# Selective scan block on eight cores: state 0's exponentials before the next chunk's input projection, and chunk loads issued by GpSimd

## The chip, the cores and the metric

The kernel runs on one Trainium2 chip, as one program on 8 of its cores. Each core computes one whole sequence by itself (cores 4 to 7 repeat the sequences of cores 0 to 3); there is no traffic between cores by design. The metric is device time in microseconds of the slowest core, from one launch. The engines are called TensorE (PE), VectorE (DVE), ScalarE (ACT), GpSimd (POOL) and SyncE (SP, which only issues DMAs).

## The reference, cut to what matters

For each of 4 sequences of 4096 tokens and 1024 channels, in fp32:

```python
xn = layernorm(x)
xr = xn @ W_in.T + b_in                    # 1024 -> 4096
xi, res = split(xr, 2)                     # 2048 each
xi = silu(causal_depthwise_conv(xi, 4))
proj = xi @ W_x.T + b_x                    # 2048 -> 2048 + 16 + 16
delta = softplus(proj[..., :2048]); B = proj[..., 2048:2064]; C = proj[..., 2064:]
dA  = exp(delta[..., None] * -exp(A_log))  # 2048 channels x 16 states
dBx = delta[..., None] * B * xi[..., None]
h = dA * h + dBx;  y = sum_n(h * C)        # in order of time
y = (y + xi * D) * silu(res)
s = y @ W_out.T + b_out
g = silu(xn @ ternary(W_ffn).T * alpha + bias)
out = x + s * g
```

## The kernel before, in words

The work of a core has three parts. The first reads `x` once and keeps mean and variance of every token. The second, most of the time, walks over 16 chunks of 256 tokens (`NC2`, `TP`). The third walks over 8 chunks of 512 tokens with the output product, the gate and the residual. The change is in the second part only, but for two waits.

In the second part channels lie on the partitions, 16 tiles of 128 (`DT_I`), and tokens along the free dimension. For a chunk j these steps follow one another:

- Input projection (`emit_p1_tensor`, `emit_p1_evacs`, `emit_winloads`): TensorE transposes the normalized `x` in four groups through two PSUM banks, ScalarE evacuates them (line 456), then TensorE does 64 weight tiles (line 433), eight output groups of eight tiles. GpSimd loads the weights into the two buffers `wino` (in the profile `p_wo`, line 397). ScalarE evacuates each output group, the first half to `xi` (line 470), the second through Silu to DRAM (line 484, `sres_s`).
- Convolution (`emit_conv`, VectorE, line 553), and Silu (`emit_silu`, ScalarE, line 515), stored to DRAM as `xi_s`.
- x projection: SyncE loads `xi_s` back as `p_xi`, 16 DMAs (line 637), and the weights `wx`, 32 DMAs into two buffers (line 651); TensorE multiplies in two groups (line 784), of twelve output tiles and of five. ScalarE's softplus (`emit_sp`, from line 713 on) follows each group.
- VectorE finishes softplus into `p_del` (line 848), forms `p_dtx` (line 856) and sets `p_y` (line 865). The latter waits for the stores of the chunk before from `p_y`.
- The scan, state by state, n = 0 to 15. ScalarE issues two DMAs that spread the rows of B and C over all partitions (`p_bcb`, lines 593 and 597, two buffers that alternate) and computes `p_da`, 16 exponentials (line 605, `emit_dA_part`). There is one buffer `p_da`, so the exponentials of state n follow the scans of state n-1 in steps of four tiles. VectorE (`emit_scan_n`) does for each four tiles a product (line 803), four scans (line 810), a product (line 818) and a sum (line 823).
- After state 15 VectorE multiplies by silu(res) (line 886); SyncE stores `v_s` (line 675).

The chunks overlap, and every engine runs its own queue in the written order. An iteration j of the loop from line 615 on writes ScalarE's queue as: exponentials of chunk j-1 for states 0 to 7, Silu of chunk j, states 8 to 11, first softplus of chunk j, states 12 and 13, second softplus, states 14 and 15, evacuations of the input projection of chunk j+1. VectorE's queue has for chunk j: softplus, `p_dtx`, `p_y`, states 0 to 7, convolution of chunk j+1, normalization of `x` of chunk j+2, states 8 to 15, the product with `p_srs`. SyncE's queue has: `p_x` of chunk j+1 (line 355), `p_xi`, `wx`, the store of `bc_s`, the loads of `p_srs` and the stores of `v_s` of chunk j-1. GpSimd's has the input projection's weights alone.

Waits are on counting semaphores with numbers worked out when the program is built: `cs` counts ScalarE's exponentials and softplus, `cv` VectorE's scan work, `cq` ScalarE's evacuations and Silus, `ck` and `ct` TensorE, names with q DMAs. `da_off` gives the place of a state's exponentials in the count of `cs`.

## Time and profile before

| | us |
|---|---|
| median of 2 runs | 13839.68 (13806.02 to 13873.34) |
| the profiled execution | 13555.67 |
| its span, slowest core (core 0) | 13554.1 |
| spans of the eight cores | 13318.9 to 13554.1 |
| busy: TensorE, VectorE, ScalarE, GpSimd | 5971.6, 7594.8, 2743.8, 585.9 |

All durations below come from the one profiled execution. Its span is the time from the first to the last instruction of the slowest core; all but 1.6 us of the execution's own time lie inside it. The page's groups give for each kind of instruction the busy time and the idle time that the engine had just before it, with what ended that idle time. VectorE is busy 56% of the span and no engine more, so waits decide, and the order of events in one chunk has to be read from the timeline.

### The profile page before, as it was taken

The numbers are of one execution on the slowest core, as the hardware profiler recorded it, in microseconds if no ns is written. First come the engines' busy times: TensorE is split into PE (matmuls) and PEld (weight loads), VectorE is DVE, ScalarE is ACT, GpSimd is POOL, SyncE is SP. The second block draws the span as 40 slices with busy tenths as digits, with TensorE's granted clock in tenths as the row PEclk, the third lists the DMA queues.
The fourth block names the chain that finished last, engine by engine and source line by source line (L and its number), as shares of the span: only waits on it lengthen the run. The fifth ranks groups of instructions, "written<-read, shape, count | busy, mean of one in ns | idle before, by whom it ended". The sixth has DMA issues, their size and how long they took to land.

```text
span 13554.1 us, 82637 instructions; the slowest of 8 cores (13318.9 to 13554.1 us)
## 1 busy us (share of the span) xinstructions
PE 5971.6 (44%) x21004; PEld 4147.0 (31%) x21004; DVE 7594.8 (56%) x10669; ACT 2743.8 (20%) x6342; POOL 585.9 (4%) x1073
## 2 busy tenths in 40 slices
PE   4634434343525261616161616162525230578787
PEld 3423333332324141414040505141414120233333
DVE  1138484848483948485757666666757589310100
ACT  1113131212122222222222222221212132000000
POOL 1000101010101010000000000000000000000000
PEclk9877777676768675858585858586867665788898
DMA  3322222222213131313131313131313120222221
GB/s 108 107 58 73 74 71 75 70 76 66 81 59 88 55 89 49 92 45 97 40 102 43 101 35 107 37 105 38 106 42 99 43 83 10 70 92 76 84 84 62
DMA packets 478991, 979.42 MB, mean 72 GB/s; under 512 B 61091, under 2 KB 291059, under 8 KB 478518
## 3 DMA queue, kind: packets, MB, share of 16 engines
q1 hardware_dynamic: 246150, 562.68, 12.8%
q0 software_dynamic: 84912, 277.17, 7.3%
q10 hardware_dynamic: 147456, 134.28, 4.4%
q8 instruction: 172, 2.82, 0.1%
q14 instruction: 301, 2.47, 0.1%
HBM read 855.93 MB, written 117.96 MB: 72 GB/s over the span
## 4 chain that ended last, share of the span: by engine, by line
DVE 38%; PE 32%; DMA 16%; issue 6%; ACT 5%; SPq 2%; ACTq 1%; DVEq 1%; POOLq 0%; POOL 0%
DVE p_h L810 14%; PE pb L433 11%; DMA p_wo<-w_in_t 11%; PE pb L784 10%; PE pb L1075 7%; DVE p_dz L803 7%; DVE p_dz L818 6%; DVE p_y L823 6%; PE pb L1083 3%; DVE p_cv L553 2%; DMA wx<-w_x_t 2%; SPq L637 1%; DMA p_x<-x 1%; DMA p_bcb<-bc_s 1%; ACT p_s L484 1%
## 5 line engine op out<-in xcount | busy, mean ns | idle before, releaser
L784 PE MATMUL pb<-p_xi,wx 128*128 128x256 f32 (+1 forms) x8704 | 2069.9, 395 | 4637.8 <-DMA wx<-w_x_t 3898.9
L784 PEld LDWEIGHTS pb<-p_xi,wx 128*128 128x128 f32 (+1 forms) x8704 | 1624.5, 192 | 5082.2 <-issue 4867.9
L803 DVE TENSOR_TENSOR p_dz<-p_dtx,p_bcb 128x1024 f32<-128x1024 f32 x1024 | 1254.7, 1225 | 3117.7 <-DMA p_bcb<-bc_s 2031.1
L433 PE MATMUL pb<-p_xnf,p_wo 128*128 128x256 f32 x8192 | 2316.3, 440 | 1148.3 <-DMA p_wo<-w_in_t 918.2
L810 DVE TENSOR_TENSOR_SCAN p_h<-p_da,hstate,p_dz 128x256 f32<-128x256 f32 x4096 | 2741.6, 732 | 109.1 <-DVE p_dz L803 3.7
L605 ACT ACTIVATE p_da<-p_del,ca 128x256 f32<-128x256 f32 x4096 | 1725.4, 496 | 3879.3 <-DVE p_h L810 3878.4
L433 PEld LDWEIGHTS pb<-p_xnf,p_wo 128*128 128x128 f32 x8192 | 1740.0, 221 | 1724.5 <-issue 1452.0
L823 DVE TENSOR_TENSOR p_y<-p_y,p_dz 128x1024 f32<-128x1024 f32 x1024 | 1254.4, 1225 | 110.3 <-DVE p_dz L818 4.6
L818 DVE TENSOR_TENSOR p_dz<-p_h,p_bcb 128x1024 f32<-128x1024 f32 x1024 | 1254.8, 1225 | 109.1 <-DVE p_h L810 3.2
L397 POOL DMA_DIRECT2D p_wo<-w_in_t x1024 | 561.6, 549 | 9844.8 <-PE pb L433 9804.5
L1075 PE MATMUL pb<-p_v,wo 128*128 128x512 f32 x2048 | 897.7, 602 | 21.5 <-DMA wo<-w_out_t 21.5
L1134 DVE TENSOR_TENSOR p_s<-p_s,p_g 128x512 f32<-128x512 f32 x64 | 39.2, 686 | 1469.7 <-ACT p_g L1125 1469.7
L1075 PEld LDWEIGHTS pb<-p_v,wo 128*128 128x128 f32 x2048 | 395.4, 194 | 519.3 <-issue 519.3
L1083 PE MATMUL pb<-p_xnf,wt 128*128 128x512 f32 x1024 | 463.2, 616 | 50.0 <-ACT p_s L1119 50.0
L484 ACT ACTIVATE p_s<-pb,cbires 128x256 f32<-128x256 f32 x256 | 107.2, 470 | 1640.0 <-PE pb L433 1576.3
L470 ACT ACTIVATE p_xi<-pb,cbixi 128x256 f32<-128x256 f32 x256 | 100.2, 475 | 1651.8 <-PE pb L433 1651.8
L553 DVE SCALAR_TENSOR_TENSOR p_cv<-p_xi,cwconv,p_cv 128x256 f32<-128x256 f32 x768 | 337.9, 481 | 41.1 <-DVE p_cv L553 0.9
L419 PE MATMUL pb<-iden_sb,p_x 128*128 128x128 f32 x256 | 49.4, 356 | 617.1 <-ACT p_xnf L456 612.9
L1083 PEld LDWEIGHTS pb<-p_xnf,wt 128*128 128x128 f32 x1024 | 202.4, 199 | 310.8 <-issue 310.8
L1119 ACT ACT_TABLE_LOAD x8 | 10.3, 1283 | 1321.7 <-PE pb L1075 1321.7
L959 PE MATMUL pb<-ones_col,p_red 128*1 128x1 f32 x2 | 0.2, 164 | 585.4 <-DVE p_red L951 585.4
L419 PEld LDWEIGHTS pb<-iden_sb,p_x 128*128 128x128 f32 x256 | 39.6, 185 | 626.8 <-issue 626.8
(89 smaller groups left out, 1915.2 us busy)
## 6 DMA issues: line engine op xcount, KB each, us to landing
p_wo<-w_in_t POOLq DMA_DIRECT2D x1056, 256.0 KB, 3.1
wx<-w_x_t SPq DMA_DIRECT2D x256, 768.0 KB, 4.3
wx<-w_x_t SPq DMA_DIRECT2D x256, 272.0 KB, 2.7
p_x<-x SPq DMA_DIRECT2D x128, 512.0 KB, 6.6
p_bcb<-bc_s ACTq DMA_DIRECT2D x512, 128.0 KB, 4.1
wo<-w_out_t SPq DMA_DIRECT2D x128, 512.0 KB, 3.4
sres_s<-p_s ACTq DMA_DIRECT2D x256, 128.0 KB, 3.0
xi_s<-p_s ACTq DMA_DIRECT2D x256, 128.0 KB, 1.7
```

The source lines that it names most:

```text
L397: p.inc(g.dma_start(out=wino[k % 2][:], in_=winT_d[k * 128:(k + 1) * 128, og * 512:(og + 1) * 512]), f"qwi{k % 2}", 16)
L433: li = t.matmul(pb[6 + oi // 2][:, (oi % 2) * TC1:(oi % 2 + 1) * TC1], wino[k % 2][:, oi * 128:(oi + 1) * 128], xnf[:, k, :], start=(k == ...
L484: li = s.activation(out=stg2[par][:, (oo % 2) * TC1:(oo % 2 + 1) * TC1], in_=bank[:, half:half + TC1], func=AF.Silu, bias=cbires[:, oo:oo ...
L553: li = v.scalar_tensor_tensor(out=cvs2[cg % 2][:, (t_ % 2) * TC1:(t_ % 2 + 1) * TC1], in0=xi[:, t_, k:k + TC1], scalar=cwconv[:, t_ * 4 + ...
L605: li = s.activation(out=da[:, t_i * TP:(t_i + 1) * TP], in_=sdel[jj % 2][:, t_i * TP:(t_i + 1) * TP], func=AF.Exp, scale=ca[:, t_i * NS + ...
L784: li = t.matmul(dst, wxb[k % 2][:, lc:lc + w], xi2[:, k * TP:(k + 1) * TP], start=st_, stop=sp_)
L803: li = v.tensor_tensor(out=dz[:], in0=sdtx[:, tp_ * TP:(tp_ + 4) * TP], in1=bap_b, op=ALU.mult)
L810: li = v.tensor_tensor_scan(out=h_all[:, (t_i % 8) * TP:(t_i % 8 + 1) * TP], data0=da[:, t_i * TP:(t_i + 1) * TP], data1=dz[:, (t_i - tp_) ...
L818: li = v.tensor_tensor(out=dz[:], in0=h_all[:, (tp_ % 8) * TP:(tp_ % 8 + 4) * TP], in1=bap_c, op=ALU.mult)
L823: li = v.tensor_tensor(out=sy_[:, tp_ * TP:(tp_ + 4) * TP], in0=sy_[:, tp_ * TP:(tp_ + 4) * TP], in1=dz[:], op=ALU.add)
L1075: li = t.matmul(pb[o][:, 0:TC], wob[k % 2][:, o * 128:(o + 1) * 128], vv[:, k * TC:(k + 1) * TC], start=(k == 0), stop=(k == DT_I - 1))
L1083: li = t.matmul(pb[o][:, 0:TC], wt[k][:, o * 128:(o + 1) * 128], xnf3[:, k * TC:(k + 1) * TC], start=(k == 0), stop=(k == DT_M - 1))
```

## The change

On ScalarE the exponentials of state 0 of a chunk are taken out of the part that follows the evacuations of the next chunk's input projection, and put ahead of those evacuations. The counts of `cs` that others wait for are moved by 16 to fit, and the exponentials of state 0 get a wait for the scans of state 15 of the chunk before, which read the same buffer. The loads of `p_x` and of `p_xi` go from SyncE's queue to GpSimd's, `p_xi` with a semaphore of its own (`qi`).

```diff
@@ emit_x1_load
-                @blk.sync
+                @blk.gpsimd
@@ da_off
-                if jj == NC2 - 1:
-                    return 16 * n
-                return 16 * n + (0 if n < 12 else 3 if n < 14 else 6)
+                if n == 0:
+                    return -16
+                return 16 * (n - 1) + (0 if jj == NC2 - 1 or n < 12
+                                       else 3 if n < 14 else 6)
@@ emit_dA_part
                         p.wait(s, "qbs", qbs_jj)
+                        p.edge(s, "cs")
...
+                            elif prevcv is not None:
+                                p.wait(s, "cv", prevcv + 5 + 16 * 15 + 4 * (t_i // 4) + 2)
@@ the loop over j: loads of p_xi
-                @blk.sync
+                @blk.gpsimd
                 def _(sy, j=j, prev=prev):
...
-                              "qs", 16)
-                qs_xi2 = p.c["qs"]
+                              "qi", 16)
+                qs_xi2 = p.c["qi"]
@@ store of bc_s
-                    p.wait(sy, "cs", csb + (230 if j >= 1 else 6))
+                    p.wait(sy, "cs", csb + (214 if j >= 1 else 6))
@@ exponentials
-                    emit_dA_part(j - 1, list(range(0, 8)), daB, prev[3],
+                    emit_dA_part(j - 1, list(range(1, 8)), daB, prev[3],
                                  prev_qbs, prevcv_prev)
...
                     emit_dA_part(j - 1, [14, 15], daB, prev[3], prev_qbs,
                                  prevcv_prev)
                 qb_j = (p.c["qb0"], p.c["qb1"])
+                emit_dA_part(j, [0], csb + (22 if j == 0 else 262), cvb, qbs_j,
+                             prev[3] if prev is not None else None)
@@ TensorE, x projection
-                            p.wait(t, "qs", qs_xi2)
+                            p.wait(t, "qi", qs_xi2)
...
-                                p.wait(t, "cs", prev[2] + (228 if j >= 2 else 4))
+                                p.wait(t, "cs", prev[2] + (212 if j >= 2 else 4))
...
-                            p.wait(t, "cs", csb + (193 if j >= 1 else 1))
+                            p.wait(t, "cs", csb + (177 if j >= 1 else 1))
@@ VectorE
-                        spb = csb + (192 if j >= 1 else 0)
+                        spb = csb + (176 if j >= 1 else 0)
@@ last chunk
-                    emit_dA_part(j, list(range(NS)), csb + (6 if j == 0 else 262),
+                    emit_dA_part(j, list(range(1, NS)), csb + (22 if j == 0 else 262),
                                  cvb, qbs_j, prevcv_prev)
```

ScalarE's queue before, in one iteration of the loop, from the exponentials of states 14 and 15 of chunk j-1 to the first evacuations of the input projection of chunk j+1:

```order
L593 DMA p_bcb<-bc_s 128x256 [waits cv]
L597 DMA p_bcb<-bc_s 128x256
L605 ACTIVATE p_da<-p_del,ca 128x256 [waits cs,cv] x16
L593 DMA p_bcb<-bc_s 128x256 [waits cv]
L597 DMA p_bcb<-bc_s 128x256
L605 ACTIVATE p_da<-p_del,ca 128x256 [waits cs,cv] x16
L450 UNCONDITIONAL_BRANCH
L456 ACTIVATE p_xnf<-pb 128x4x128 [waits ck] x4
L470 ACTIVATE p_xi<-pb,cbixi 128x256 [waits ck,cp]
```

The same place now, where lines have moved on by four at most:

```order
L609 ACTIVATE p_da<-p_del,ca 128x256 [waits cs,cv] x16
L595 DMA p_bcb<-bc_s 128x256 [waits cv]
L599 DMA p_bcb<-bc_s 128x256
L609 ACTIVATE p_da<-p_del,ca 128x256 [waits cs,cv] x16
L582 UNCONDITIONAL_BRANCH
L595 DMA p_bcb<-bc_s 128x256 [waits cv,qbs,cs]
L599 DMA p_bcb<-bc_s 128x256
L609 ACTIVATE p_da<-p_del,ca 128x256 [waits cv] x16
L450 UNCONDITIONAL_BRANCH
L456 ACTIVATE p_xnf<-pb 128x4x128 [waits ck] x4
L470 ACTIVATE p_xi<-pb,cbixi 128x256 [waits ck,cp]
```

Between the exponentials of state 15 of chunk j-1 and the evacuations now stand the two DMAs and 16 exponentials of state 0 of chunk j; the first of them waits for `cv`, VectorE's count.

GpSimd's queue, where + marks what it has in addition now; `p_wo` are the weights of the input projection of a chunk, `p_x` the tokens of the chunk after it:

```order
 L387 UNCONDITIONAL_BRANCH
 L397 DMA p_wo<-w_in_t 128x512 [waits ck] x64
+L348 UNCONDITIONAL_BRANCH
+L355 DMA p_x<-x 128x1024 [waits ck]
+L355 DMA p_x<-x 128x1024
+L628 UNCONDITIONAL_BRANCH
+L641 DMA p_xi<-xi_s 128x256 [waits cv,ct,qt0,qt1]
+L641 DMA p_xi<-xi_s 128x256 x15
 L387 UNCONDITIONAL_BRANCH
 L397 DMA p_wo<-w_in_t 128x512 [waits ck] x64
```

The first two weight loads of a projection, which had nothing ahead of them, now stand behind the loads of `p_xi` and their wait for the stores of `xi_s`.

SyncE's queue before, in one iteration:

```order
L355 DMA p_x<-x 128x1024 [waits ck]
L355 DMA p_x<-x 128x1024
L624 UNCONDITIONAL_BRANCH
L637 DMA p_xi<-xi_s 128x256 [waits cv,ct,qt0,qt1]
L637 DMA p_xi<-xi_s 128x256 x15
L644 UNCONDITIONAL_BRANCH
L651 DMA wx<-w_x_t 128x1536 [waits ct] x16
L651 DMA wx<-w_x_t 128x544 [waits ct] x16
```

And now, from the stores of `v_s` of one iteration to the `wx` loads of the next:

```order
L673 DMA p_srs<-sres_s 128x256 [waits cv,qt0,qt1]
L673 DMA p_srs<-sres_s 128x256 x15
L679 DMA v_s<-p_y 128x256 x16
L648 UNCONDITIONAL_BRANCH
L655 DMA wx<-w_x_t 128x1536 [waits ct] x16
L655 DMA wx<-w_x_t 128x544 [waits ct] x16
```

The first `wx` loads of a chunk follow the stores of `v_s` directly, with only TensorE's count `ct` to wait for.

## Rows read from the trace of the kernel before

**Rows 1.** The page: its first line, and one group of its part 5.
```profile
span 13554.1 us, 82637 instructions; the slowest of 8 cores (13318.9 to 13554.1 us)
...
L803 DVE TENSOR_TENSOR p_dz<-p_dtx,p_bcb 128x1024 f32<-128x1024 f32 x1024 | 1254.7, 1225 | 3117.7 <-DMA p_bcb<-bc_s 2031.1
```

**Rows 2.** Waits of VectorE: us in total, times, longest.
```profile
DVE p_dz L803 <- DMA p_bcb<-bc_s: 2031.1, 24, 223.8
...
DVE p_dz L803 <- ACT p_da L605: 900.7, 28, 180.1
```

**Rows 3.** Timeline of ScalarE, one projection: start, us, what [idle before <-releaser].
```profile
6253.82 1.71 ACT L605 ACTIVATE p_da<-p_del,ca 128x256 f32<-128x256 f32 x4 [5.14 <-DVE p_h L810]
6255.54 1.28 ACT L456 ACT_TABLE_LOAD   x1
6256.83 1.09 ACT L456 ACTIVATE p_xnf<-pb 128x512 f32<-128x512 f32 x2
...
6283.99 1.57 ACT L470 ACTIVATE p_xi<-pb,cbixi 128x256 f32<-128x256 f32 x4 [23.78 <-PE pb L433]
6317.44 1.57 ACT L470 ACTIVATE p_xi<-pb,cbixi 128x256 f32<-128x256 f32 x4 [31.89 <-PE pb L433]
...
6473.72 0.84 ACT L484 ACTIVATE p_s<-pb,cbires 128x256 f32<-128x256 f32 x2 [24.45 <-PE pb L433]
...
6477.52 0.33 ACTq L593 DMA_DIRECT2D p_bcb<-bc_s  x1
```

**Rows 4.** Timeline of VectorE around the same projection, and once in chunk 13.
```profile
6173.92 1.23 DVE L803 TENSOR_TENSOR p_dz<-p_dtx,p_bcb 128x1024 f32<-128x1024 f32 x1 [12.32 <-ACT p_da L605]
...
6229.11 1.22 DVE L803 TENSOR_TENSOR p_dz<-p_dtx,p_bcb 128x1024 f32<-128x1024 f32 x1 [0.24 <-DVE hstate L828]
...
6256.71 1.23 DVE L803 TENSOR_TENSOR p_dz<-p_dtx,p_bcb 128x1024 f32<-128x1024 f32 x1 [0.24 <-DVE hstate L828]
...
6299.69 1.43 DVE L856 TENSOR_TENSOR p_dtx<-p_del,p_xi 128x256 f32<-128x256 f32 x4
6310.81 4.29 DVE L865 TENSOR_SCALAR p_y<-p_xi,cdv 128x256 f32<-128x256 f32 x16 [9.69 <-DMA v_s<-p_y]
6486.98 1.22 DVE L803 TENSOR_TENSOR p_dz<-p_dtx,p_bcb 128x1024 f32<-128x1024 f32 x1 [171.87 <-DMA p_bcb<-bc_s]
...
10335.75 1.23 DVE L803 TENSOR_TENSOR p_dz<-p_dtx,p_bcb 128x1024 f32<-128x1024 f32 x1 [9.82 <-ACT p_da L605]
```

**Rows 5.** The chain that ended last, from Silu to the x projection: start, us, what.
```profile
6740.66 1.71 DMA xi_s<-p_s
...
6757.78 6.41 DMA wx<-w_x_t
...
6764.32 2.04 PE pb L784 x4
```

**Rows 6.** Timeline of SyncE, beside the projection and before the x projection.
```profile
6289.92 7.47 SPq L669 DMA_DIRECT2D p_srs<-sres_s  x16
6297.43 8.36 SPq L675 DMA_DIRECT2D v_s<-p_y  x16
6305.89 0.89 SPq L355 DMA_DIRECT2D p_x<-x  x2
...
6742.44 15.23 SPq L637 DMA_DIRECT2D p_xi<-xi_s  x16
```

**Rows 7.** Timeline of GpSimd, at the program's start and at the projection's end.
```profile
8.01 0.53 POOL L117 DMA_DIRECT2D hmask<-halo_mask  x1
...
6474.12 0.54 POOL L397 DMA_DIRECT2D p_wo<-w_in_t  x1 [5.17 <-PE pb L433]
6477.35 0.54 POOL L397 DMA_DIRECT2D p_wo<-w_in_t  x1 [2.69 <-issue]
```

**Rows 8.** Timeline of ScalarE and of VectorE before the projection of chunk 1.
```profile
646.22 1.09 ACT L456 ACTIVATE p_xnf<-pb 128x512 f32<-128x512 f32 x2
...
646.55 1.43 DVE L856 TENSOR_TENSOR p_dtx<-p_del,p_xi 128x256 f32<-128x256 f32 x4
```

More of the change, by code:

```diff
@@ L32, in __init__ @@
         self.c = {}
-        for name in ("qs", "qg", "ct", "cv", "cs", "qw0", "qw1", "qt0", "qt1", "qb0", "qb1", "qbs", "qr", "qv", "cp", "ck", "cq", "qwi0", "qwi1", "qx"):
+        for name in ("qs", "qg", "ct", "cv", "cs", "qw0", "qw1", "qt0", "qt1", "qb0", "qb1", "qbs", "qr", "qv", "cp", "ck", "cq", "qwi0", "qwi1", "qx", "qi"):
             self.s[name] = es.enter_context(nc.semaphore(name))
@@ L793, in build_nc @@
                     emit_p1_tensor(j + 1, ckT)
-                daB2 = csb + (6 if j == 0 else 262)
+                daB2 = csb + (22 if j == 0 else 262)
                 def emit_scan_n(v, j, n, qb_j, daB2):
@@ L936, in _ @@
                 p.wait(sy, "qx", p.c["qx"])
+                p.wait(sy, "qi", p.c["qi"])
                 for k in range(DT_M):
@@ L1183, in _ @@
             p.wait(g, "qx", p.c["qx"])
+            p.wait(g, "qi", p.c["qi"])
     return nc
```

## The prediction, made before the changed kernel was run

> **What bounds the kernel now.** I read the page's span and its groups first, then VectorE's waits, then one chunk in the timelines of ScalarE and VectorE, then the chain of waits where the next chunk's projection begins. The span is 13554.1 us, and the dearest work on VectorE stands next to 3117.7 us of idle time before line 803 [rows 1]. VectorE's waits say who ends it: 2031.1 us end with a DMA of `p_bcb`, 900.7 us with ScalarE's `p_da` [rows 2]. Neither is slow in itself. The timeline shows why: ScalarE runs its queue in order, and the first exponentials of a chunk stand behind all evacuations of the next chunk's input projection.
>
> Take chunk 8 (the 16 chunks are built alike but for the first and the last). ScalarE issues the last exponentials of state 15 of chunk 7 at 6253.82, loads the table for Identity, and begins to evacuate the transposes for the input projection of chunk 9 at 6256.83; the last group of four evacuations begins at 6473.72, and only then, at 6477.52, does it ask for `p_bcb` of state 0 of chunk 8 [rows 3]. VectorE meanwhile runs state 15, the product with `p_srs`, softplus and `p_dtx`, and starts `p_y` at 6310.81; after that it is idle 171.87 us until 6486.98 [rows 4]. During those 172 us TensorE and ScalarE do the input projection. So one chunk is a ring: input projection (some 220 us), states 0 to 7, convolution, states 8 to 14, then the next input projection. State 15 and what follows it on VectorE lie beside the projection and cost nothing today.
>
> **Step A, the evacuations wait for VectorE (slower).** The change puts the exponentials of state 0 ahead of the evacuations. They read `p_del` after softplus, so ScalarE now waits for VectorE's last `p_dtx`, with all evacuations queued behind it, and TensorE waits for those evacuations: it can do two of four transpose groups and no more. The last `p_dtx` group starts at 6299.69 and takes 1.43, so it ends at 6301.1 [rows 4]. Sixteen exponentials at 1.71/4 = 0.43 us are 6.8 us, and the Identity table 1.28 [rows 3]: the first evacuation starts at about 6309.3 in place of 6256.83, 52.5 us later. The new DMA of `p_bcb` on ScalarE's queue waits for state 14, long done by then, and no exponential waits for its landing. The wait for the store of `p_bc` is met as well.
>
> **Step B, state 0 goes into the shadow (faster).** VectorE starts state 0 once `p_y` is written, at 6315, and ends it at 6343, while the projection runs. The first state after the projection is then state 1. A state takes 6256.71 - 6229.11 = 27.6 us [rows 4]. A and B together: 52.5 - 27.6 = +24.9 us a chunk. State 15 and softplus were covered by the projection; now they are on the ring, and that cover was worth more than the one state that takes their place. The input projections of chunks 2 to 15 follow this pattern: 14 x 24.9 = +349 us.
>
> The projection of chunk 1 has no state 15 before it. There evacuation began at 646.22, and the last `p_dtx` ends at 646.55 + 1.43 = 648.0 [rows 8]; with table, exponentials and table (1.28 + 6.8 + 1.28) it begins at 657.4, 11.2 us later, minus 27.6: -16 us. Chunk 15 has no projection after it and changes by nothing.
>
> **Step C, `p_xi` and `p_x` leave SyncE's queue (faster).** Before, SyncE issued 16 loads of `p_xi` in 15.23 us and only then the weights `wx`, whose 6.41 us TensorE had to wait for; from the last store of `xi_s` to the first matmul it is 6764.32 - 6740.66 = 23.7 us [rows 5, 6]. Now the first two `wx` loads depend on nothing and lie ready. GpSimd issues a load in 0.53 us [rows 7], so 16 take 8.5, if the DMA engines keep up; SyncE's 15.23 for the same count says that they may not. The gain is between nothing (GpSimd no better, landing of `p_xi` in place of that of `wx`) and 6.4 + 6.7 = 13.1. I take 5, near the `wx` load alone less the landing of the last `p_xi`. On the ring this counts only where VectorE waits for softplus on ScalarE, before state 12: 12.32 us in chunk 7, 9.82 in chunk 13 [rows 4]; I count 12.3. That is also the most that can be got. Fifteen chunks: 15 x -5 = -75 us, bounds 0 and -185.
>
> The Trainium skill, SBUF — State Buffer, "SBUF: two separate sides", says that a DMA issued from GpSimd can be starved of descriptors while VectorE runs an operation in a two-port mode. That speaks against moving `p_xi` to GpSimd, which now issues beside state 8. By it Step C would be a loss, and it is the fourth rival below.
>
> **Step D, less traffic under the projection (faster).** The second of the eight output groups of the projection took 6317.44 - 6283.99 = 33.5 us, the six after it (6473.72 - 6317.44)/6 = 26.0 each [rows 3]. In the slow one SyncE issued 16 loads of `p_srs`, 16 stores of `v_s` and two loads of `p_x`, from 6289.92 to 6306.8 [rows 6]. The first two batches now come before the projection starts (6309), and `p_x` goes to GpSimd behind the projection's own weights. The two `wx` loads, 768 KB each, take `p_x`'s place. I take 6 of the 7.5 us; bounds 0 and 9: 14 x -6 = -84 us.
>
> **Step E, the `p_bcb` after the projection (nothing).** It was asked for at 6477.52 and let VectorE go at 6486.98, 9.5 us [rows 3, 4], beside two weight prefetches on GpSimd at 6474.12 and 6477.35 [rows 7]. These move behind `p_xi`; two loads of `p_x` of 512 KB take their place, a little earlier. I take 0. It can gain no more than 5.6, since table and four exponentials end at about 6481.4, and I bound the loss by the 7.5 us that such loads cost in Step D: 15 times, -84 to +111.
>
> **Sum.** 349 - 16 - 75 - 84 + 0 = +174 us on the profiled execution's 13555.67: 13730 us, a factor of 1.0128. The two runs shown have a median of 13839.68 and lie 2.1% above that execution; the factor on the median gives 14017 us.
>
> **Rivals.**
> First, the shadow is free. If the evacuations were held back by less than 27.6 us, the change would gain; with no delay it is 15 x -27.6 = -414, and -75 of Step C: 13839.68 x (1 - 489/13555.67) = 13340. For it speaks that VectorE's idle 171.87 us could hold six states. Against it: ScalarE's order is fixed, and state 15 and softplus take VectorE from 6256.71 to 6301.1 before the first exponential can start. 5%.
> Second, the small gains at their best: the stall before state 12 goes whole (-185), Step D gives 9 (-126), Step E 5.6 (-84): 349 - 16 - 395 = -62, so 13777, and 13897 half way between that and the forecast. For it: SyncE's 15.23 us and the `wx` load are both off the path. Against: all 16 x 128 KB of `p_xi` still have to land behind the same last store. 20%.
> Third, slower by over 2%: the gains don't come. `p_xi` lands no sooner, the `wx` prefetches run into the start of the projection as `p_x` did, and `p_x` delays `p_bcb`. The place is the start and the end of the projection, the price 349 - 16 = +333 (14180) up to +444 with 7.5 us for `p_bcb` (14293). It decides from the point where Steps C to E together give less than 4 us a chunk. 21%.
> Fourth, GpSimd is held off by VectorE while it issues `p_xi`, and the x projection starts some 15 us later than I take it, a little over half of state 8; the stall before state 12 grows by as much: 174 + 75 + 225 = +474, 14324. That is the rule of the Trainium skill named above. Against it is the trace: GpSimd issued weight loads through state 15, and the output group in which it did so was not the slow one [rows 3, 4]. 4%.
>
> **How the numbers follow.** Forecast 50%, its own range 13900 to 14115. About 2% is what a measurement of this kernel can tell from no change. Faster by over 2% is the first rival, 0.05; within 2% the forecast and the second, 0.50 + 0.20; slower by over 2% the third and fourth, 0.25. The range is that of the bounds, 13780 to 14290; it leaves out the first and fourth rival and some of the ends.
>
> **What would show it.** Right: evacuation of the projection starts 28 us after state 15 ends, in place of during it; VectorE runs one state alone, then idles some 190 us (6533 less 6343 in the old trace's times); the chunk's period is longer by about 12 us; idle before state 12 falls from 12 to about 7 us; the second output group is no slower than the others. Wrong: an evacuation start that moves by less than 28 us, or a stall before state 12 that grows. The forecast fails as a whole if the projection itself gets shorter or longer by more than 15 us in its new place.

## The result, and the profile after

The changed kernel takes 14125.38 us (median of 11 runs, 14029.94 to 14333.59); the kernel before, run beside it on the same chip, 13892.68 us (median of 10, 13749.41 to 14031.12). The ratio is 1.0174, with a 95% interval of 1.0095 to 1.0253: slower by 1.7%, next to a forecast of 1.28%; whether it is more than 2% the interval leaves open. Medians here and below are over all runs of a kernel, while a ratio with an interval leaves out those in which one half of the chip was disturbed, so the two need not agree to the last per cent.

The page of the changed kernel, its first line and three of its groups (total busy us, mean ns, then idle time of the engine just before them and what ended most of it):

```profile
span 14138.3 us, 82911 instructions; the slowest of 8 cores (13824.7 to 14138.3 us)
...
L809 DVE TENSOR_TENSOR p_dz<-p_dtx,p_bcb 128x1024 f32<-128x1024 f32 x1024 | 1254.9, 1226 | 3535.0 <-DMA p_bcb<-bc_s 2280.7
...
L419 PE MATMUL pb<-iden_sb,p_x 128*128 128x128 f32 x256 | 51.9, 370 | 1362.1 <-ACT p_xnf L456 1357.9
...
L641 POOL DMA_DIRECT2D p_xi<-xi_s x256 | 135.3, 537 | 3677.1 <-DMA xi_s<-p_s 3675.7
```

VectorE's work costs the same (1254.9 us for line 809, 1254.7 before), but it stands idle 3535.0 us ahead of it in place of 3117.7 [rows 1]. The second group is where the change shows most directly: TensorE's transposes for the next projection now wait for ScalarE's evacuations far longer. The waits of TensorE for that one cause, in us in total, times, longest, first of the kernel before and then of the changed one:

```profile
PE pb L419 <- ACT p_xnf L456: 612.9, 16, 46.3
```

```profile
PE pb L419 <- ACT p_xnf L456: 1357.9, 16, 98.5
```

Sixteen waits of 38.3 us became sixteen of 84.9. The timeline of ScalarE around the projection of the changed kernel that answers to the one shown before [rows 3] (start, us, what, idle before and its releaser):

```profile
6447.26 1.71 ACT L609 ACTIVATE p_da<-p_del,ca 128x256 f32<-128x256 f32 x4 [5.13 <-DVE p_h L816]
...
6495.19 0.48 ACTq L599 DMA_DIRECT2D p_bcb<-bc_s  x1
6495.75 1.28 ACT L609 ACT_TABLE_LOAD   x1 [46.79 <-issue]
6497.04 6.48 ACT L609 ACTIVATE p_da<-p_del,ca 128x256 f32<-128x256 f32 x16
6503.54 1.28 ACT L456 ACT_TABLE_LOAD   x1
6504.84 1.09 ACT L456 ACTIVATE p_xnf<-pb 128x512 f32<-128x512 f32 x2
...
6732.98 0.84 ACT L484 ACTIVATE p_s<-pb,cbires 128x256 f32<-128x256 f32 x2 [25.24 <-PE pb L433]
...
6736.62 0.41 ACTq L595 DMA_DIRECT2D p_bcb<-bc_s  x1
```

The last exponentials of state 15 start at 6447.26. Before, the evacuations began 3.0 us after that point (6253.82 to 6256.83); now they begin 57.6 us after it, at 6504.84. ScalarE has nothing to do for 46.79 of these, and at their end it runs state 0's sixteen exponentials between two table loads. VectorE over the same stretch:

```profile
6474.85 1.23 DVE L824 TENSOR_TENSOR p_dz<-p_h,p_bcb 128x1024 f32<-128x1024 f32 x1
...
6493.15 1.43 DVE L862 TENSOR_TENSOR p_dtx<-p_del,p_xi 128x256 f32<-128x256 f32 x4
6504.91 4.29 DVE L871 TENSOR_SCALAR p_y<-p_xi,cdv 128x256 f32<-128x256 f32 x16 [10.33 <-DMA v_s<-p_y]
6509.11 1.22 DVE L809 TENSOR_TENSOR p_dz<-p_dtx,p_bcb 128x1024 f32<-128x1024 f32 x1
6536.29 0.17 DVE L834 COPY hstate<-p_h 128x8 f32<-128x8 f32 x1
6742.17 1.23 DVE L809 TENSOR_TENSOR p_dz<-p_dtx,p_bcb 128x1024 f32<-128x1024 f32 x1 [205.71 <-DMA p_bcb<-bc_s]
```

State 15's last products are at 6474.85, the last `p_dtx` ends at 6494.58, and ScalarE's first new instruction, the DMA of `p_bcb`, is issued a moment later. State 0 runs in the shadow from 6509.11 to 6536.5. Then VectorE idles 205.71 us to the end of the projection, more than the 171.87 before [rows 4], although it has one state less to do after it. As a mean over all cores and the chunks built alike this idle time is 193.1 us, and 187.0 when the changed kernel was traced again, against 169.9 in the unchanged kernel traced again.

### The profile page after: what moved, and what is told of

It is laid out like the page before. It is cut to its first block, busy times and chain, and to the rows that moved or that the text cites. A ratio compares the mean times of both kernels' runs of the same rounds, so it can differ in the third digit from the quotient of the medians.

```text
span 14138.3 us, 82911 instructions; the slowest of 8 cores (13824.7 to 14138.3 us)
## 1 busy us (share of the span) xinstructions
PE 6486.0 (46%) x21004; PEld 4424.7 (31%) x21004; DVE 7593.4 (54%) x10669; ACT 2759.6 (20%) x6358; POOL 725.3 (5%) x1361
## 4 chain that ended last, share of the span: by engine, by line
DVE 37%; PE 35%; DMA 14%; issue 6%; ACT 5%; ACTq 1%; POOL 1%; SPq 1%; DVEq 1%; POOLq 0%
DVE p_h L816 13%; PE pb L790 12%; PE pb L433 11%; DMA p_wo<-w_in_t 9%; PE pb L1082 7%; DVE p_dz L809 6%; DVE p_dz L824 6%; DVE p_y L829 6%; PE pb L1090 4%; DVE p_cv L553 2%; DMA wx<-w_x_t 2%; ACT p_da L609 1%; DMA p_x<-x 1%; ACT p_s L484 1%; POOL p_xi L641 1%
## 5 line engine op out<-in xcount | busy, mean ns | idle before, releaser
L790 PE MATMUL pb<-p_xi,wx 128*128 128x256 f32 (+1 forms) x8704 | 2336.9, 433 | 4108.8 <-DMA p_xi<-xi_s 3090.5
L790 PEld LDWEIGHTS pb<-p_xi,wx 128*128 128x128 f32 (+1 forms) x8704 | 1791.6, 211 | 4651.6 <-issue 4365.7
L809 DVE TENSOR_TENSOR p_dz<-p_dtx,p_bcb 128x1024 f32<-128x1024 f32 x1024 | 1254.9, 1226 | 3535.0 <-DMA p_bcb<-bc_s 2280.7
L433 PE MATMUL pb<-p_xnf,p_wo 128*128 128x256 f32 x8192 | 2436.1, 457 | 993.5 <-DMA p_wo<-w_in_t 729.0
L433 PEld LDWEIGHTS pb<-p_xnf,p_wo 128*128 128x128 f32 x8192 | 1807.7, 230 | 1621.7 <-issue 1325.2
L824 DVE TENSOR_TENSOR p_dz<-p_h,p_bcb 128x1024 f32<-128x1024 f32 x1024 | 1254.7, 1225 | 109.1 <-DVE p_h L816 3.2
L1082 PE MATMUL pb<-p_v,wo 128*128 128x512 f32 x2048 | 980.6, 646 | 23.2 <-DMA wo<-w_out_t 23.2
L1090 PE MATMUL pb<-p_xnf,wt 128*128 128x512 f32 x1024 | 506.8, 663 | 50.1 <-ACT p_s L1126 50.1
L641 POOL DMA_DIRECT2D p_xi<-xi_s x256 | 135.3, 537 | 3677.1 <-DMA xi_s<-p_s 3675.7
```

The source lines that it names most:

```text
L433: li = t.matmul(pb[6 + oi // 2][:, (oi % 2) * TC1:(oi % 2 + 1) * TC1], wino[k % 2][:, oi * 128:(oi + 1) * 128], xnf[:, k, :], start=(k == ...
L641: p.inc(sy.dma_start(out=xi2[:, t_i * TP:(t_i + 1) * TP], in_=xi2_d[:, t_i * T + j * TP: t_i * T + j * TP + TP]), "qi", 16)
L790: li = t.matmul(dst, wxb[k % 2][:, lc:lc + w], xi2[:, k * TP:(k + 1) * TP], start=st_, stop=sp_)
L809: li = v.tensor_tensor(out=dz[:], in0=sdtx[:, tp_ * TP:(tp_ + 4) * TP], in1=bap_b, op=ALU.mult)
L824: li = v.tensor_tensor(out=dz[:], in0=h_all[:, (tp_ % 8) * TP:(tp_ % 8 + 4) * TP], in1=bap_c, op=ALU.mult)
L1082: li = t.matmul(pb[o][:, 0:TC], wob[k % 2][:, o * 128:(o + 1) * 128], vv[:, k * TC:(k + 1) * TC], start=(k == 0), stop=(k == DT_I - 1))
```

## How the periods are compared

One number is read from each trace for each cause, as a mean over the 8 cores and the 14 chunks that are built alike: the period from chunk to chunk; the projection, from its first evacuation to the end of its last; from the last Silu of the convolution to the first matmul of the x projection (`Silu->x`); the first of the two groups of the x projection, from its first matmul to ScalarE's first softplus (in the row "six, softplus later" that softplus stands behind state 12's exponentials, and its 100.0 is no slower TensorE); VectorE's idle time before state 12; and where the first evacuation stands against the end of state 15's last scan. All in us.

```
kernel                        period  projection  Silu->x  x group 0  state 12  evac - state 15
before (its first trace)       690.1     215.9      20.1      90.0      12.4      -24.5
before, control                702.1     220.5      20.3      97.2      19.7      -24.5
changed                        722.0     218.0      17.8      95.7      16.0      +30.1
changed, again                 722.2     213.0      18.6      99.4      19.9      +30.1
order alone                    711.4     205.6      21.0      94.7      17.7      +30.1
queues alone                   706.1     225.7      18.6      98.2      18.9      -24.5
queues alone, again            703.3     226.0      17.9      96.1      16.4      -24.5
wait alone                     734.9     209.1      20.7      95.6      18.2      +21.3
one state in mid-projection    681.5     232.2      20.9      94.7      17.4      -24.5
six states                     559.6     244.7      22.7      94.6      18.6      -24.5
six states, GpSimd             551.4     244.5      19.0      91.6      12.5      -24.5
six, softplus later            550.0     241.9      18.2     100.0       0.2      -24.5
changed, wx held               716.0     208.6      19.0      96.2      17.1      +30.1
```

The first trace of before is not a fair partner for all of this: its x projections ran at a higher granted clock than those of most later executions, of either kernel. The control, the unchanged kernel traced again, shows it. Windows of the first group of one x projection (length, then busy us and instructions of PE, PEld, DVE, ACT and POOL, granted TensorE clock, DMA share, GB/s), of the first trace of before, of the control (core 3), and of the changed kernel, there with 10 us out of an earlier x projection ahead:

```profile
6764.00:6855.00 91.00, 86.56 (x384) 74.90 (x384) 84.39 (x100) 18.53 (x42) 0.00 (x0) 0.97 0.43 133
```

```profile
6863.00:6967.00 104.00, 101.35 (x384) 84.99 (x384) 89.32 (x105) 18.17 (x41) 0.00 (x0) 0.81 0.40 116
```

```profile
6287.00:6297.00 10.00, 10.00 (x40) 8.47 (x39) 9.24 (x12) 3.41 (x8) 0.00 (x0) 0.81 0.39 114
...
6985.00:7089.00 104.00, 100.62 (x384) 84.74 (x384) 93.88 (x111) 20.26 (x46) 0.00 (x0) 0.82 0.37 116
```

The same 384 matmuls take 91 us at a granted clock of 0.97 and 104 us at 0.81, which is neither of its two levels (1.0 is 2.4 GHz, 0.5 is 1.2). TensorE is busy all through both. The unchanged kernel does it as well as the changed one, so this is no effect of the change, and the last part of the program, whose code the change does not touch, says the same: 1954 us in the first trace of before, 2022 in the control, 2079 in the changed kernel (means of the cores). So the span's difference, 14138.3 - 13554.1 = 584 us, is no measure of the change; 125 us of it are in untouched code, and the medians differ by 233. Causes below are read against the control.

The input projection hangs on the clock as well. Two projections of the control, of one core:

```profile
7636.00:7867.00 231.00, 163.45 (x520) 121.12 (x520) 46.12 (x94) 14.73 (x35) 34.44 (x64) 0.75 0.34 101
10417.00:10623.00 206.00, 133.46 (x520) 100.37 (x520) 45.98 (x94) 15.09 (x36) 34.67 (x62) 0.94 0.36 109
```

The same 520 matmuls take 231 us at a mean granted clock of 0.75 and 206 at 0.94. So the projections of all cores and of the same 14 chunks are sorted here by the granted clock of each (mean length in us, 10 to 76 projections in each cell):

```
kernel               mean clock   below 0.8   0.8 to 0.9   over 0.9
before, control         0.850       228.6       221.5        211.6
changed                 0.811       222.0       215.0        207.8
changed, again          0.825       218.8       211.1        203.0
order alone             0.879       214.7       208.7        201.3
queues alone            0.785       227.8       221.1          -
queues alone, again     0.811       230.6       222.2        214.4
wait alone              0.867       218.0       210.0        203.8
changed, wx held        0.868       218.9       210.2        202.2
```

Between the lowest and the highest clock lie 13 to 17 us in one and the same kernel, and the two traces of the changed kernel are 3 to 5 us apart even at a like clock. A difference of a few us between two rows of the first table is therefore no effect of an edit until the clock is taken out of it. The changed kernel and the queues alone, four traces, have the lowest mean clocks of this table, but with `wx` held, where the loads are on GpSimd too, it is 0.868: that these loads lower the clock isn't shown.

## The experiments

The unchanged kernel's seven runs beside the first four experiments lie between 13460.67 and 13879.58 us. A difference of medians of 100 to 200 us is less than that, so for the small edits the traces decide and the medians only agree or don't.

### The control: the kernel before once more

No edit.

> The kernel before, unchanged, as a control for TensorE's granted clock. In the profile of before shown first, the x projections of all cores ran with no stretch at a granted clock of 0.81; in the profiles of the changed kernel and of the four experiments 7% to 84% of the x projection's time was at 0.81. If that comes from the chip, this execution shows such stretches too and x projection groups of 91 to 98 us in place of 89 to 91. If it comes from the changed order or queues, this execution shows none. Time: the same as before, within 1%.

13847.62 us (4 runs), 13864.08 for the 17 runs of before beside it. Its period is 702.1 us against 690.1 in the first trace; its idle time before state 12 is 19.7 us, not 12.4, since that stall ends with the x projection and that runs at the clock granted. Every size taken from the first trace that has TensorE in it is some per cent short for a usual execution.

### The order alone

The changed kernel with both loads back on SyncE:

```diff
             def emit_x1_load(c):
-                @blk.gpsimd
+                @blk.sync
...
-                @blk.gpsimd
+                @blk.sync
                 def _(sy, j=j, prev=prev):
```

> The changed kernel with the loads of p_x and p_xi back on SyncE: the new order of ScalarE's queue alone. Theory (the ring): the evacuations of 14 projections start some 52 us later and one state of 27.6 us goes into the shadow, +333 us in all as worked out, less up to 84 us for the quieter second output group: +250 to +333 us over the kernel before (+1.8% to +2.4%), with the idle time before state 12 at its old 10 to 15 us. Rival (the queue move is what costs): no slower than the kernel before, within 0.5%.

13944.41 us (4 runs) against 13759.34 (7): +185 us, less than the 250 to 333 expected. The evacuations begin 30.1 us after state 15's end, as in the changed kernel, and the wait that shows it is of the same size (TensorE's waits of this kernel):

```profile
PE pb L419 <- ACT p_xnf L456: 1400.7, 16, 102.3
```

So the order alone makes the kernel slower: by 1.35% in the medians, by 9.3 us a chunk in the traces, where the changed kernel has 1.7% and 19.9 us. What it did not share with the changed kernel is the length of the projection: 205.6 us, 15 shorter than the control's 220.5. At a like clock it is 10 to 14 shorter, and 2 to 7 shorter than the changed kernel's. That gain comes with the delay itself, and is taken up below.

### The queues alone, twice

The kernel before with the two loads on GpSimd:

```diff
             def emit_x1_load(c):
-                @blk.sync
+                @blk.gpsimd
...
-                @blk.sync
+                @blk.gpsimd
                 def _(sy, j=j, prev=prev):
...
-                              "qs", 16)
-                qs_xi2 = p.c["qs"]
+                              "qi", 16)
+                qs_xi2 = p.c["qi"]
```

> The kernel before with the loads of p_x and p_xi issued by GpSimd: the queue move alone. Theory (as predicted): the x projection starts 5 us earlier and the idle time before state 12 falls from 12 to about 7 us; p_x no longer lands under the projection; -75 to -120 us (-0.5% to -0.9%). Rival, from the changed kernel's profile, where that idle time grew to about 22 us: having the first weights ready makes TensorE run the x projection at a lower granted clock, or GpSimd loads p_xi no sooner, so that state 12 waits 15 to 25 us and the kernel is slower than before by up to 150 us (+1.1%).

13917.76 us (4 runs) against 13759.34: +158, where a gain had been expected. Since the runs scatter by more than that, the same kernel was run again with more of them.

> The queue move alone a second time, with more rounds, beside the unchanged kernel. If its +1.2% came from the chip's clock, it is now within 0.6% of before, with stretches at 0.81 as frequent as in the unchanged kernel. If the move itself costs, it is again 1% or more slower, and its x projection has more of its time at 0.81 than that of the unchanged kernel.

13842.2 us (12 runs) against 13864.08 (17), -0.2% by the medians; the ratio is 1.0134 (1.0032 to 1.0235), a small loss. The two measures lie either side of nothing, so no size can be given, and neither of the two outcomes expected is picked; but the 75 us that I had put on the queues are a gain of 0.5%, and neither shows that much. In the traces 2 us are gained from the last Silu to the x projection (20.3 to 17.9 and 18.6), and the projection is longer by 5 (220.5 to 225.7 and 226.0). Most of these 5 us are clock: at a like clock the two traces are -1 to +3 us from the control.

### The wait alone

The kernel before, with the changed kernel's wait for the last `p_dtx` and without anything moved into the shadow:

```diff
                 if j + 1 < NC2:
+                    @blk.scalar
+                    def _(s, cvb=cvb):
+                        p.wait(s, "cv", cvb + 4)
                     emit_p1_evacs(j + 1, ckT)
```

> The kernel before with only a wait of ScalarE for VectorE's last p_dtx ahead of the evacuations; no exponential is moved. Theory: evacuation starts at 6301.2 in place of 6256.8, 44.4 us later in each of 14 projections, and nothing goes into the shadow: 14 x 44.4 = +622 us, less up to 84 us for the quieter second output group: +540 to +622 us (+3.9% to +4.5%). Rival (a later evacuation is absorbed, since VectorE idles 172 us in each chunk): less than +100 us.

14312.5 us (4 runs) against 13759.34: +553 us, as expected, and the dearest of the small edits. It is the prediction's Step A by itself, and it settles the first rival: there is no slack ahead of the evacuations, or this edit would have cost nothing. The wait moves the first evacuation by 45.8 us (from -24.5 to +21.3) and the period by 32.8; of the 13.0 us between the two 11.4 are a shorter projection (209.1) and 1.5 a shorter stall before state 12. VectorE's waits for the DMA after the projection, and TensorE's for the evacuations:

```profile
DVE p_dz L806 <- DMA p_bcb<-bc_s: 1973.8, 19, 218.2
```

```profile
PE pb L419 <- ACT p_xnf L456: 1273.0, 16, 94.3
```

### The same state, hidden without holding up the evacuations

If the loss comes from where the exponentials stand and not from their being hidden, state 0 behind the second output group, when VectorE has long finished `p_dtx`, must gain. The edit is cut to its main lines; the loads are back on SyncE, and the exponentials of state 0 no longer stand ahead of the evacuations.

```diff
+HM = 1
+PLACE = {1: [0]}
...
+                  hoist(og)
...
+                def hoist(og, j=j, csb=csb, cvb=cvb, qbs_j=qbs_j, prev=prev):
+                    for n in PLACE.get(og, []):
+                        emit_dA_part(j, [n], csb + (6 + 16 * HM if j == 0 else 262),
+                                     cvb, qbs_j, prev[3] if prev is not None else None)
```

> State 0's exponentials stand behind the second output group's evacuation, in the middle of the projection, with the loads on SyncE as before. By then VectorE has finished p_dtx, so nothing waits. Theory: no delay of the projection and 27.6 us of scan in the shadow in each of 15 projections: -414 us (-3.0%), -290 us if the exponentials and two table loads hold TensorE up by 8 us each time. Rival (the first state after the projection is not on the ring, the end of the projection or a DMA is): within 0.5% of the kernel before.

13642.89 us (6 runs) against 13759.34: -116 us, where 290 to 414 were expected, and the period is 681.5 against 702.1. The sign is as expected and the evacuations begin where they did (-24.5), but the gain is 20.6 a chunk in the traces and not 27.6, and less in the medians, whose 0.8% is less than such runs can tell by themselves. The projection is 11.7 us longer (232.2), while the stall before state 12 is shorter by 2.3. So a state in the shadow is not free either. Some 3 of the 11.7 us are clock (mean 0.817 for 0.850, by the slope of the table above); that the rest comes from the 16 exponentials and two table loads that ScalarE has more to do between evacuations is likely, not shown.

### Six states through the projection

`HM = 6`, `PLACE = {1: [0], 2: [1], 3: [2], 4: [3], 5: [4], 6: [5]}`: one state's exponentials behind each of six output groups.

> States 0 to 5, one behind each of the output groups 1 to 6 of the next chunk's projection, loads on SyncE as before. Theory (the ring of projection and scans is what bounds): VectorE scans through the projection and its idle 172 us go. A chunk is then VectorE's own work: 16 x 27.6 + 32 for convolution and normalization + 35 for the product, softplus and p_y with its wait + 5 and 12 of waits = 526 us in place of about 695: 14 x -169 = -2370 us and some more for chunk 0, about -17%. If ScalarE, which waits for the scans in between, holds the projection up by 60 us, -11%. Rival (throughput of DMA or TensorE bounds, the idle time only moves to other waits): within 3% of before.

> As the kernel with six states in the projection, with p_x and p_xi issued by GpSimd as in the changed kernel. Theory: the x projection is off VectorE's path by then, so the queues make no difference over 1%. Rival (the queue move costs by itself): slower than the same with SyncE by 1% or more.

With the loads on SyncE 11910.92 us (5 runs) against 13864.08, -14.1% where 17% had been expected; with the loads on GpSimd 11691.85 us (4 runs), a ratio of 0.8309 (0.8247 to 0.8372). Between the two no difference over 1% was expected; their medians are 1.8% apart, but their runs overlap (11751.97 to 12072.89 and 11458.68 to 11908.93), so the queue isn't shown to matter here. Both versions beat the kernel before and the changed one. The page with the loads on GpSimd, and the waits of VectorE:

```profile
span 11457.1 us, 83119 instructions; the slowest of 8 cores (11296.3 to 11457.1 us)
...
PE 6063.1 (53%) x21004; PEld 4219.5 (37%) x21004; DVE 7593.4 (66%) x10669; ACT 3001.8 (26%) x6566; POOL 731.1 (6%) x1361
```

```profile
DVE p_dz L821 <- DMA p_bcb<-bc_s: 431.0, 60, 63.7
...
DVE p_dz L821 <- ACT p_da L615: 416.3, 82, 25.0
```

VectorE is busy the same 7593 us, now 66% of the span, and its waits for `p_bcb` shrink to 431.0 us from 2031.1 [rows 2]. ScalarE's timeline, one round of the pattern, and the next beginning:

```profile
4766.54 1.28 ACT L489 ACT_TABLE_LOAD   x1 [13.92 <-PE pb L435]
4767.84 0.84 ACT L489 ACTIVATE p_s<-pb,cbires 128x256 f32<-128x256 f32 x2
...
4773.06 1.28 ACT L615 ACT_TABLE_LOAD   x1 [2.30 <-issue]
4774.36 6.49 ACT L615 ACTIVATE p_da<-p_del,ca 128x256 f32<-128x256 f32 x16
4798.84 1.28 ACT L489 ACT_TABLE_LOAD   x1 [17.99 <-PE pb L435]
```

Per group it waits 14 to 18 us for TensorE, evacuates, loads a table, runs the 16 exponentials of a state. The table loads ahead of the evacuations are not on the path here, since ScalarE idles before them. The projection is nevertheless 24 us longer than the control's (244.5). With the loads on SyncE the period was to be 526 us and is 559.6, and VectorE's idle time in that trace says where the 34 us are: 13.9 at state 0, whose exponentials wait for the second output group, 3 to 4 more than elsewhere in each of states 3 to 6, and 18.6 before state 12 where 12 had been counted.

### Softplus later

The six-state version still stalls before state 12. In this one the first softplus moves behind the exponentials of state 12, and the counts of `cs` are moved to fit (not shown):

```diff
+                if prev is not None:
+                    emit_dA_part(j - 1, [12], daB, prev[3], prev_qbs,
+                                 prevcv_prev)
                 emit_sp(0)
                 if prev is not None:
-                    emit_dA_part(j - 1, [12, 13], daB, prev[3], prev_qbs,
+                    emit_dA_part(j - 1, [13], daB, prev[3], prev_qbs,
                                  prevcv_prev)
```

> The kernel with six states in the projection and GpSimd's loads, with the first softplus behind the exponentials of state 12 in place of ahead of them. Theory: VectorE's idle 12 us before state 12 goes, since those exponentials no longer stand behind softplus; the softplus of 19 us fits under state 12's 27.6. 15 x -12 = -180 us against the kernel with six states (-1.6%), -100 us if some of it comes back before state 13. Rival (TensorE's second group, now released later, becomes late): within 0.5% of that kernel, with the idle time before state 14.

11749.9 us (4 runs), no faster than 11691.85. The idle time before state 12 falls from 12.5 to 0.2 us and comes back before state 14, 12 to 14 us; the period is 550.0 us against 551.4. The rival was right: the x projection ends when it ends, and softplus delays whichever state stands behind it. TensorE's and VectorE's waits show both ends of the move:

```profile
PE pb L805 <- ACT p_del L730: 291.1, 16, 24.2
```

```profile
DVE p_dz L824 <- ACT p_da L615: 455.1, 109, 59.8
```

TensorE's second group of the x projection waits longer for its buffers (291.1 us; 167.8 in the six-state version), and VectorE waits 455.1 us for `p_da` where the six-state version had 416.3.

### The changed kernel again, and its `wx` loads held back

The wait for the end of the projection's matmuls ahead of the first `wx` load, in the changed kernel:

```diff
                         for k in range(DT_I):
+                            if g == 0 and k == 0:
+                                p.wait(sy, "ck", S["ck_mmend"][j])
                             p.wait(sy, "ct", ctb + 16 * g + k - 1)
```

> The changed kernel, unchanged, beside the next one on the same chip: slower than before by 1% to 2.5%, projections (from the first evacuation to the last) of 212 to 220 us.

> The changed kernel, with SyncE's first wx load of a chunk held back until TensorE has ended the input projection of that chunk. Theory: the two wx loads of 768 KB that follow the stores of v_s run into the start of the next projection and take 4 to 8 us of its first two output groups; held back, the projection is 4 to 8 us shorter and the kernel 14 times that, 56 to 110 us, faster than the changed kernel (0.4% to 0.8%), with the second output group at 24 to 25 us in place of 28. Rival (the longer projections of the changed kernel come from the granted clock alone): the second output group stays at 28 us and the time within 0.3%.

14081.99 us for the changed kernel (4 runs, +2.4% over 13756.53), 14058.34 with `wx` held (4 runs, ratio 1.0199, 1.007 to 1.0327): 24 us apart, less than either can be told by. The traces say 208.6 against 213.0 us for the projection and 26.0 against 26.7 for its second output group; the theory had wanted 24 to 25, the rival 28. But the granted clock was higher with `wx` held, 0.868 for 0.825, and at a like clock the two traces are within 1 us of each other. So no cost of the `wx` prefetch at the head of the projection is shown, and the rival, the clock, explains this difference. Of the 7 to 12 us by which the projection is longer in the changed kernel than with the order alone the clock explains some 5; 2 to 7 remain.

## Why the prediction was right, and where its steps were not

The forecast was a factor of 1.0128 with the range 13780 to 14290; measured are 1.0174 (1.0095 to 1.0253) and 14125.38 us. That is inside the range and 10 us above the main forecast's own 13900 to 14115. The ring held: what is late after the change is the evacuation of the projection, and what VectorE gets for it is one state. The range, from a small gain to +3.3%, is too wide to have tested the small terms, and they missed by a few us each.

Of the signs named ahead, the evacuation starts 30.1 us after state 15's scans (28 forecast), and VectorE idles 193.1 and 187.0 us after its one state (190). The second output group, 27.7 and 26.7 us, is about as long as the others (24 to 29). The period grew by 19.9 us and not by about 12, and the stall before state 12 did not fall to 7 (Step C).

**Step A, right, 2 us short.** Against state 15's end the evacuations moved by 30.1 + 24.5 = 54.6 us; 52.5 was forecast. The rows from 6494.58 to 6504.84 have what was left out: a load of the exponential table of 1.28 us ahead of the sixteen exponentials, and the issue of the two DMAs, 0.9 us, behind `p_dtx`. The prediction counted one table load for the projections of chunks 2 to 15, and two for chunk 1. In chunk 1 the first evacuation stood 10.1 us behind the last `p_dtx` (671.34 to 681.48); 9.4 was forecast.

**Step B, right.** State 0 takes 6536.46 - 6509.11 = 27.4 us in the shadow. A and B together are +27.0 a chunk for +24.9. It is the term that decides, and the runs bear it: the wait alone, without Step B, costs 553 us; the order alone has the later evacuations still, by 8.8 us, and yet a period 23.5 us shorter than the wait alone; and the same state without Step A gains 116.

**Step C, mis-sized: 5 us forecast, about 2 measured.** The half that was worked out from a row held: GpSimd issued 16 loads in 8.45 us, 8.5 forecast, and the wait of TensorE for `wx` went. The half that was chosen did not: I took the gain from the issue times and set too little for the transfer. Issue and start of the x projection in the changed kernel, GpSimd's timeline and the chain that ended last:

```profile
6970.57 8.45 POOL L641 DMA_DIRECT2D p_xi<-xi_s  x16 [241.95 <-DMA xi_s<-p_s]
```

```profile
6968.33 1.71 DMA xi_s<-p_s
...
6978.49 6.89 DMA p_xi<-xi_s
...
6985.73 4.61 PE pb L790 x10
```

From the last store to the first matmul it is 17.4 us here, and of these 6.89 are the last load's own way, behind 15 others of 128 KB. With the order alone, where SyncE issues the loads, in 11.7 us in the mean and not 8.5, the last `p_xi` lands 18.0 us behind the last Silu; in the two traces of the changed kernel it is 17.5 and 18.3. So the faster issue gained nothing, and the 2 us are the wait for `wx`. In this chunk the time from the store is 6.3 less than in rows 5, but over all chunks and cores the time from Silu to the x projection fell only from 20.3 to 17.8 and 18.6. The idle time before state 12, where it had to be seen, is 16.0 and 19.9 us in two traces of the changed kernel, 19.7 in the control. It did not fall to 7; compared with the first trace alone it would even have seemed to grow, which I had named as a sign of error. There the granted clock spoke, not the queue: the stall ends with the x projection, whose first group ran at a mean clock of 0.97 in the first trace of before, 0.89 in the control and 0.92 and 0.86 in the changed kernel's two.

**Step D, right: 4 to 5 us for 6 in the group, 2.5 to 7.5 in the whole projection.** The second output group fell from 31.5 us (control, mean of cores) to 27.7 and 26.7, since the batches of `p_srs` and `v_s` now come ahead of the projection; SyncE's timeline:

```profile
6483.37 7.46 SPq L673 DMA_DIRECT2D p_srs<-sres_s  x16
6490.87 8.09 SPq L679 DMA_DIRECT2D v_s<-p_y  x16
```

Both are issued before 6499, and the first evacuation is at 6504.84; before, they ended 49 us behind it [rows 3, 6]. With the order alone the group is 23.6 us and the projection 15 shorter; with the queues moved as well only 2.5 to 7.5 shorter. A good part of that difference is the granted clock. At a like clock the changed kernel's projection is 4 to 7 us shorter than the control's in its first trace and 9 to 10 in the second, the order alone's 10 to 14. So the delay makes the projection quieter, and the loads on GpSimd take 2 to 7 us of that back. What does so stays open. At a like clock `wx` accounts for nothing; that `p_x` is now loaded at the end of the projection, by GpSimd's queue, wasn't tried apart.

**Step E, nothing forecast, 1.2 us gained.** From the last evacuation to VectorE's first scan it is 8.1 us (9.3 in the control). No delay of the kind that `p_x` might bring is seen.

**The sum.** Against the control: 27.0 (A and B), -2.5 (projection), -3.7 (stall before state 12), -1.2 (E) are 19.6 a chunk; the period is longer by 722.0 - 702.1 = 19.9. Forecast were 24.9 - 5 - 6 = 13.9. The difference is 2.1 in A and B, and some 4 in Steps C to E. Part of it is clock: the projections of this trace ran at a mean of 0.811, the control's at 0.850.

**The rivals.** The first, that the shadow is free, is excluded by the wait alone. The second, the gains at their best, wanted the whole stall gone, and it stayed. Of the third the mechanism is partly real, since in the new order a projection with the loads on GpSimd is longer than without, by 2 to 7 us at a like clock, but its price is not: Steps C to E did give 7.4 us a chunk in the first trace, above the 4 from which it was to decide. The fourth was that VectorE holds GpSimd off while it issues `p_xi`. It did not: 16 loads were issued in 8.45 us, 0.53 each, the same as at the program's start [rows 7]. But more than half of these loads went out while VectorE idled ahead of state 8, and the others beside scans and products. Beside another operation of VectorE it does happen. GpSimd and VectorE in the kernel before:

```profile
1396.78 0.54 POOL L397 DMA_DIRECT2D p_wo<-w_in_t  x1 [5.38 <-PE pb L433]
1399.32 3.05 POOL L397 DMA_DIRECT2D p_wo<-w_in_t  x1 [2.00 <-PE pb L433]
```

```profile
1397.96 4.29 DVE L865 TENSOR_SCALAR p_y<-p_xi,cdv 128x256 f32<-128x256 f32 x16 [13.76 <-DMA v_s<-p_y]
```

The second weight load takes 3.05 us to issue in place of 0.54, and ends 0.1 us behind the last of the sixteen operations on `p_y`. On the eight cores of this trace 67 issues of a weight load took over 0.7 us; every one of them lies beside these operations and ends 0.12 us behind the last of the sixteen, and beside scans and products none is that long. The Trainium skill, SBUF — State Buffer, "SBUF: two separate sides", warns that VectorE in a two-port mode can starve a DMA issued from GpSimd. For `p_y` this trace agrees in its effect, by up to 3.1 us, though it doesn't say in which mode an operation runs; beside scans and products it shows nothing of the kind. So the argument against this rival, that GpSimd issued through state 15 unhindered, was right for state 8 and would not have been for loads issued beside `p_y`.

## What to carry to other kernels

An engine with an in-order queue is priced by what stands behind an instruction, not by the instruction: sixteen exponentials of 6.5 us cost 27 us a chunk (9 us where a shorter projection gave most of it back), because their wait stood ahead of evacuations on which TensorE hung. So look for a place in the queue where the wait is already met. Here it was two output groups further on, and there the same move gained, 21 us a chunk in the traces; six of them gained 14% to 17%.

And trace the unchanged kernel a second time before taking any wait as a target: one execution's stall of 12.4 us was 19.7 in the next, with no edit, at a lower granted clock. The same holds for any stage of TensorE that two kernels are compared by: sort its occurrences by clock first.

## What the runs showed of the hardware

The granted clock of TensorE stood at 0.81 for whole x projections, between the two levels, in the unchanged kernel as in the changed one. There 384 matmuls took 104 us, and 91 at 0.97; 520 matmuls of an input projection took 231 us at 0.75 and 206 at 0.94. The kernel before alone ran in 13460.67 us at a mean clock of 0.746 and in 13866.68 at 0.706.

The issue time of a DMA says little of when it lands. Sixteen loads of 128 KB took SyncE 15.23 us in one chunk before [rows 6] and 11.7 in the mean of the order alone, GpSimd 8.45 in the changed kernel; yet the last of them landed 18.0 us behind the Silu in the one, 17.5 and 18.3 in the two traces of the other.

A DMA issue of GpSimd was held while VectorE ran the sixteen operations on `p_y` back to back: up to 3.1 us for 0.54, in 67 issues of the kernel before, all released 0.12 us behind the last of the sixteen.
